# The second feed-forward projection as seven half-size products per tile

### What is the reference?

```python
def fake_quant_weight(w, bits=8):
    qmax = 2.0 ** (bits - 1) - 1
    scale = jnp.max(jnp.abs(w)) / qmax
    return jnp.clip(jnp.round(w / scale), -qmax - 1, qmax) * scale

def qat_lora_linear(x, W, b, A, B):
    base = jnp.einsum('bsi,oi->bso', x, fake_quant_weight(W)) + b
    return base + 2.0 * jnp.einsum('bsr,or->bso', jnp.einsum('bsi,ri->bsr', x, A), B)

x = _layernorm(x + attention(x))                       # x: 8 x 8192 x 1024, d = 1024
h = jax.nn.gelu(qat_lora_linear(x, W_fc, b_fc, A_fc, B_fc), approximate=False)     # f = 4096
x = _layernorm(x + qat_lora_linear(h, W_proj, b_proj, A_proj, B_proj))
```

### Which lines change?

The 512 tokens of a tile, the 4096 terms of the contraction and the 1024 outputs are each cut in two, and the four quarter products of y are formed from seven products of half size, as Strassen's method does. A product has 32 matmuls: 2 groups of 128 tokens with 16 steps of contraction each, and 512 outputs. Two of the products take h as it is, and for five VectorE forms a sum or a difference of two quarters of `h_sb` in one of two buffers `cb`. VectorE adds each product, scaled, to one or two quarters of the residual tile. The seven weight factors (two quarters of the weight and five sums) are formed at the end of the rounding in pass 1 and stored to memory as 14 pieces of 1 MB. In pass 2 the pieces of the second projection are read again for every tile, through eight buffers `piece` in place of the four of `WpjT`, on SyncE's queue; the residual rows are loaded behind them, and the biases are added to all four groups of a tile together. The PSUM banks of the h stage and of the products are taken from one ring.

```diff
+KH = NFC // 2
+NPC = 8
...
+PRODUCTS = [
+    (3, [(0, 1, 1), (1, 1, 1)]),
+    (4, [(0, 0, 1), (1, 0, 1)]),
+    (1, [(0, 1, 1), (0, 0, -1)]),
+    (2, [(0, 0, 1), (1, 1, 1)]),
+    (6, [(0, 0, 1)]),
+    (0, [(1, 0, 1), (1, 1, -1)]),
+    (5, [(1, 1, 1)]),
+]
+NP = len(PRODUCTS)
+NUPD = 2 * sum(len(u) for _, u in PRODUCTS)
+COMBOS = [((0, 0), (0, 1), 1), ((0, 0), (1, 1), 1), ((0, 1), (1, 1), -1), ((1, 0), (1, 1), 1),
+          ((1, 0), (0, 0), -1)]
+NCB = len(COMBOS)
...
-    wpq_d = nc.dram_tensor("wpq", [FF, D], BF16, kind="Internal").ap()
+    wpq_d = nc.dram_tensor("wpq", [NP, 2, 128, KH // 2 * 512], BF16, kind="Internal").ap()
...
-    qo = [sb1(f"qo{i}", [128, 1024], BF16) for i in range(2)]
+    qo = sb1("qo", [128, 9 * 512], BF16)
...
     x1_fm = sb2("x1_fm", [128, 8 * T1], BF16)
-    WpjT = [sb2(f"WpjT{i}", [128, 8 * D], BF16) for i in range(4)]
+    piece = [sb2(f"piece{i}", [128, KH // 2 * 512], BF16) for i in range(NPC)]
+    cb = [sb2(f"cb{i}", [128, KH * 256], BF16) for i in range(2)]
...
     R2 = lambda k, gr: rows2[:, 4 * k + gr % 4:4 * k + gr % 4 + 1]
-    pFF = [s2.enter_context(nc.psum_tensor(f"pF{i}", [128, 1024], F32)) for i in range(2)]
-    pF = lambda n: pFF[n % 4 // 2][:, n % 2 * 512:n % 2 * 512 + 512]
-    pP = [s2.enter_context(nc.psum_tensor(f"pP{i}", [128, 1024], F32)) for i in range(2)]
+    pB = [s2.enter_context(nc.psum_tensor(f"pB{i}", [128, 512], F32)) for i in range(8)]
+    pF = lambda n: pB[(n + 2) % 4]
+    pM = lambda p, s: pB[(2 * p + 4) % 8 + s]
...
     def sync_prog(e):
...
+                    quantised(e)
                     sp_x1T(e, 0)
                 if n == NSLOT:
-                    load_wpj(e, 0)
+                    for q in range(2):
+                        load_piece(e, q)
                 if c == NCH - 1 and s == 4:
                     e.wait_ge(p_o, NCH)
-                    load_wpj(e, 1)
+                    for q in range(2, 4):
+                        load_piece(e, q)
...
+        for q in range(4, 6):
+            load_piece(e, q)
         e.wait_ge(p_wo, 2 * NCH)
-        load_wpj(e, 3)
-        pass1_done(e)
-        e.dma_start(out=bpb[:], in_=bproj_d.broadcast_to([128, D])).then_inc(d_bp, 16)
-        for gr in range(NCH):
-            sp_xr(e, gr)
-            if gr % CPT == CPT - 1:
-                sp_x1T(e, gr // CPT + 1)
+        for q in range(6, NPC):
+            load_piece(e, q)
+        for t in range(NT1):
+            sp_x1T(e, t + 1)
+            for q in range(2 * NP * t + NPC, 2 * NP * (t + 1) + NPC):
+                load_piece(e, q)
+            if t + 1 < NT1:
+                for ic in range(CPT):
+                    load_xr(e, CPT * (t + 1) + ic)
         gr = NCH - 1
...
+    def load_piece(e, q):
+        if q >= 2 * NP * NT1:
+            return
+        if q >= NPC:
+            p, hf = (q - NPC) // 2, q % 2
+            if hf == 0:
+                e.wait_ge(p_pc, p + 1)
+            else:
+                e.wait_ge(p_h2, 2 * p + 2)
+        e.dma_start(out=piece[q % NPC][:], in_=wpq_d[PRODUCTS[q // 2 % NP][0], q % 2]
+                    ).then_inc(d_pc[q % NPC], 16)
...
+            elif j % 2 == 1:
+                k = (j - 32) // 2
+                e.wait_ge(v_cq, NCB * (k + 1))
+                e.dma_start(out=wpq_d[:, k // (KH // 2), :, k % (KH // 2) * 512:
+                                      k % (KH // 2) * 512 + 512].transpose([1, 0, 2]),
+                            in_=qo[:, 512:8 * 512].rearrange("p (m x) -> p m x", x=512)
+                            ).then_inc(d_qs[0], 16)
             sp_ring(e, NJ + NB + j + NRING)
...
+            for p in range(NP):
+                pe_product(e, t, p)
+    def pe_product(e, t, p):
+        g = NP * t + p
+        if p == 0:
+            e.wait_ge(a_g, NFC * t + KH)
             if t == 0:
-                pe_y_first(e)
+                e.wait_ge(v_r1, 2 * NCH)
+        if p == 1:
+            e.wait_ge(a_g, NFC * (t + 1))
+        if p >= 2:
+            e.wait_ge(v_cb, NCB * t + p - 1)
+        for hf in range(2):
+            q = 2 * g + hf
+            if g < NP * NT1 - 1:
+                e.wait_ge(d_pc[q % NPC], 16 * (q // NPC + 1))
+            elif hf == 0:
+                for i in (q, q + 1):
+                    e.wait_ge(d_pc[i % NPC], 16 * (i // NPC + 1))
+                for s in range(2):
+                    for k in range(KH):
+                        mm = pe_term(e, t, p, s, k)
+                    mm.then_inc(p_h2, 1)
+            if g == NP * NT1 - 1:
                 continue
-            for ic in range(CPT):
-                gr = CPT * t + ic
-                e.wait_ge(v_r2, gr - 1)
-                for hf in range(2):
-                    for fc in range(NFC):
-                        if ic == 0 and hf == 0:
-                            e.wait_ge(a_g, NFC * t + fc + 1)
-                        mm = e.matmul(pP[gr % 2][:, hf * 512:hf * 512 + 512],
-                                      h_sb[:, fc * T1 + ic * 128:fc * T1 + ic * 128 + 128],
-                                      WpjT[fc // 8][:, fc % 8 * D + hf * 512:fc % 8 * D + hf * 512 + 512],
-                                      start=(fc == 0), stop=(fc == NFC - 1))
+            for s in range(2):
+                if hf == 0 and p >= 4:
+                    e.wait_ge(v_r2, last_upd(t, p - 4, s))
+                elif hf == 0 and p < 2 and t > 0:
+                    e.wait_ge(v_r2, last_upd(t - 1, p + 4, s))
+                for k in range(8 * hf, 8 * hf + 8):
+                    mm = pe_term(e, t, p, s, k)
+                if hf == 1:
                     mm.then_inc(p_h2, 1)
+            if hf == 0:
+                mm.then_inc(p_pc, 1)
+    def pe_term(e, t, p, s, k):
+        if p < 2:
+            fc = k + KH * p
+            a = h_sb[:, fc * T1 + 256 * p + 128 * s:fc * T1 + 256 * p + 128 * s + 128]
+        else:
+            a = cb[p % 2][:, k * 256 + 128 * s:k * 256 + 128 * s + 128]
+        w = piece[(2 * (NP * t + p) + k // 8) % NPC]
+        return e.matmul(pM(p, s)[:], a, w[:, k % 8 * 512:k % 8 * 512 + 512],
+                        start=(k == 0), stop=(k == KH - 1))
...
+        k, odd = (j - 32) // 2, j % 2
+        if j < 32:
+            if j >= 2:
+                e.wait_ge(d_qs[odd], 16 * (j // 2))
+            dst = halves(qo[:, odd * 1024:odd * 1024 + 1024])
+        else:
+            if odd == 0:
+                e.wait_ge(d_qs[0], 16 * (16 + k))
+                e.wait_ge(d_qs[1], 16 * 16)
+            dst = halves(qo[:])[:, 0:3:2, :] if odd else halves(qo[:])[:, 1:9:7, :]
+        e.scalar_tensor_tensor(dst, halves(wst[(NJ + NB + j) % NRING][:]), -MAGIC, halves(pS[:]),
                                OP.add, OP.add).then_inc(v_q, 1)
         e.wait_ge(v_q, j + 1)
...
-        e.tensor_scalar_mul(R2(1, gr), R2(0, gr), -1.0 / D).then_inc(v_var, 1)
-        e.wait_ge(v_var, 2 * gr + 1)
+        if j >= 32:
+            sums = ([(3, 1, 2, OP.add), (4, 8, 2, OP.subtract), (5, 0, 1, OP.subtract),
+                     (7, 0, 2, OP.add)] if odd else [(6, 1, 8, OP.add)])
+            for out, a, b, op in sums:
+                e.tensor_tensor(qo[:, out * 512:out * 512 + 512], qo[:, a * 512:a * 512 + 512],
+                                qo[:, b * 512:b * 512 + 512], op).then_inc(v_cq, 1)
...
+    def dve_combo(e, t, i):
+        if i == 0:
+            e.wait_ge(a_g, NFC * (t + 1))
+            if t == 0:
+                e.wait_ge(p_wo, 2 * NCH)
+        if i >= 2:
+            e.wait_ge(p_h2, 2 * (NP * t + i) + 2)
+        quarter = lambda hi, f: h_sb[:].rearrange("p (f i) -> p f i", i=T1)[
+            :, KH * f:KH * f + KH, 256 * hi:256 * hi + 256]
+        a, b, sign = COMBOS[i]
+        e.tensor_tensor(cb[i % 2][:].rearrange("p (f i) -> p f i", i=256), quarter(*a), quarter(*b),
+                        OP.add if sign > 0 else OP.subtract).then_inc(v_cb, 1)
+    def dve_update(e, t, p, s):
+        e.wait_ge(p_h2, 2 * (NP * t + p) + s + 1)
+        for u, (hi, col, sign) in enumerate(PRODUCTS[p][1]):
+            gr = CPT * t + 2 * hi + s
+            if p < 2:
+                e.wait_ge(g_xb, gr + 1)
+            if half_done(t, hi, col, s, p):
+                e.wait_ge(v_r2, half_done(t, hi, col, s, p))
+            last = half_done(t, hi, col, s) == upd_no(t, p, s, u)
+            xh = xr[gr % 4][:, col * 512:col * 512 + 512]
+            e.scalar_tensor_tensor(xh, pM(p, s)[:], svm[:, 1:2] if sign > 0 else svm[:, 2:3], xh,
+                                   OP.mult, OP.add, accum_out=R2(col, gr) if last else None
+                                   ).then_inc(v_r2, 1)
...
-        for gr in range(NCH - 1):
-            if gr % CPT == 0 and gr > 0:
-                dve_norm(e, gr - 1)
-            dve_r2(e, gr)
-            if gr % CPT != CPT - 1:
-                dve_norm(e, gr)
-        dve_last(e)
+        for t in range(NT1):
+            for i in range(2):
+                dve_combo(e, t, i)
+            if t == 0:
+                pass1_done(e)
```

(104 more changed lines are left out.)

141 lines of the change are left out of this document (62 added, 79 removed).

### What does the profiler show before the change?

How to read it: one execution, slowest core, us unless ns; L and a number is a source line. 1 busy time by engine, 2 the same in 40 slices (tenths; PEclk the granted TensorE clock), 3 DMA queues, 4 the chain that set the end, 5 groups by cost and what they waited for, 6 DMA issues and landing times.

```text
span 2870.7 us, 40929 instructions; the slowest of 8 cores (2853.1 to 2870.7 us)
## 1 busy us (share of the span) xinstructions
PE 2810.8 (98%) x14470; PEld 1326.4 (46%) x14470; DVE 908.9 (32%) x1820; ACT 933.0 (33%) x1587; POOL 479.2 (17%) x437
## 2 busy tenths in 40 slices
PE   6999999999999899999999999999999999999999
PEld 2454545445445454444444444444444444444444
DVE  2677876666666553100100100101101001001001
ACT  2333333333333246133233142232232242332331
POOL 1211212332332221200100101101101101101001
PEclk9999999999999999999999999999999999999999
DMA  9999989999988967511311312212113113113101
GB/s 181 193 228 225 239 192 193 206 199 210 192 199 211 180 185 217 140 52 44 89 42 47 88 30 59 74 42 62 59 37 81 59 30 88 49 40 89 45 30 45
DMA packets 299383, 335.20 MB, mean 117 GB/s; under 512 B 209760, under 2 KB 231520, under 8 KB 298624
## 3 DMA queue, kind: packets, MB, share of 16 engines
q1 hardware_dynamic: 255904, 218.03, 31.6%
q0 software_dynamic: 43136, 114.27, 16.9%
q10 hardware_dynamic: 144, 0.26, 0.0%
HBM read 237.58 MB, written 100.66 MB: 118 GB/s over the span
## 4 chain that ended last, share of the span: by engine, by line
PE 92%; DMA 5%; DVE 1%; issue 1%; SPq 0%; ACT 0%; POOL 0%; DVEq 0%; ACTq 0%; POOLq 0%
PE pF L696 29%; PE pP L682 29%; PE pR L547 12%; PE pR L552 7%; PE pR L605 7%; DMA o2f<-ap 2%; PE pR L696 2%; PE pF L716 1%; DMA WvT<-wvT 1%; PE pP L716 1%; PE pA L593 1%; PE pA L590 1%; PE pS L581 1%; PE pA L564 1%; DMA wpq<-qo 1%
## 5 line engine op out<-in xcount | busy, mean ns | idle before, releaser
L696 PE MATMUL pF<-x_fm,WfcT 128*128 128x512 bf16 x3856 | 834.9, 379 | 0.0
L682 PE MATMUL pP<-WpjT,h_sb 128*128 128x512 bf16 x3840 | 831.2, 379 | 0.0
L696 PEld LDWEIGHTS pF<-x_fm,WfcT 128*128 128x128 bf16 x3856 | 377.2, 98 | 455.1 <-issue 0.4
L682 PEld LDWEIGHTS pP<-WpjT,h_sb 128*128 128x128 bf16 x3840 | 375.7, 98 | 453.1
L998 ACT ACTIVATE h_sb<-pF,bfc_sb,svm 128x512 bf16<-128x512 f32 x482 | 372.5, 777 | 407.1 <-PE pF L696 406.7
L525 POOL DMA_DIRECT2D y<-xr x63 | 36.1, 573 | 1499.0 <-DVE xr L919 1499.0
L1053 ACT ACTIVATE junk<-xr 128x1024 bf16<-128x1024 f32 x63 | 66.5, 1055 | 607.5 <-DVE xr L879 607.5
L917 DVE RECIPROCAL rows<-rows 128x1 f32<-128x1 f32 x63 | 10.3, 164 | 799.2 <-ACT rows L1070 799.2
L547 PE MATMUL pR<-x_fm,WqT 128*128 128x512 bf16 x1024 | 237.1, 381 | 24.6 <-ACT WqT L1076 24.6
L879 DVE SCALAR_TENSOR_TENSOR xr<-pP,svm,xr 128x1024 f32<-128x1024 f32 x61 | 78.3, 1284 | 565.2 <-PE pP L682 565.2
L605 PE MATMUL pR<-WoT,o2f 128*128 128x512 bf16 x1024 | 243.5, 381 | 8.6 <-DMA o2f<-ap 8.6
(11 more groups left out here) (104 smaller groups left out, 1922.2 us busy)
## 6 DMA issues: line engine op xcount, KB each, us to landing
xr<-x SPq DMA_DIRECT2D x64, 512.0 KB, 7.1
wst<-wfcT SPq DMA_DIRECT2D x64, 512.0 KB, 6.7
x1s<-xr POOLq DMA_DIRECT2D x64, 512.0 KB, 7.0
wst<-wprojT SPq DMA_DIRECT2D x64, 512.0 KB, 5.8
xr<-x1s SPq DMA_DIRECT2D x64, 512.0 KB, 3.6
y<-xr POOLq DMA_DIRECT2D x63, 512.0 KB, 3.0
x1b<-x1s POOLq DMA_DIRECT2D x16, 1024.0 KB, 9.1
x_fm<-xT POOLq DMA_DIRECT2D x15, 1024.0 KB, 19.8
```

What stands on the lines that cost most here:

```text
L682: mm = e.matmul(pP[gr % 2][:, hf * 512:hf * 512 + 512], h_sb[:, fc * T1 + ic * 128:fc * T1 + ic * 128 + 128], WpjT[fc // 8][:, fc % 8 * D ...
L696: mm = e.matmul(ph, WfcT[fc // 8][:, dc * 1024 + fc % 8 * 128:dc * 1024 + fc % 8 * 128 + 128], x1_fm[:, dc * T1:(dc + 1) * T1], start=(dc ...
```

### How fast was the old version?

| | before |
|---|---|
| profiled execution, its time | 2872.23 us |
| its span, slowest core | 2870.7 us |
| span, all cores | 2853.1 to 2870.7 us |
| granted TensorE clock, all cores | 0.995 to 0.998 |
| TensorE matmul busy | 2810.8 us (98%) |
| VectorE busy | 908.9 us (32%) |
| ScalarE busy | 933.0 us (33%) |
| GpSimd busy | 479.2 us (17%) |
| VectorE, 790 to 990 us | 134.19 us busy |
| VectorE, 990 to 1260 us | 83.78 us busy |
| DMA share, 790 to 990 us and 990 to 1260 us | 0.88 at 197 GB/s, 0.57 at 157 GB/s |
| DMA, the h stage of one tile (1556 to 1593 us) | share 0.00, 1 GB/s |
| DMA, the y stage of one tile (1500 to 1538 us) | share 0.35, 101 GB/s |
| matmuls of the second projection | 4096 (256 in each of 16 tiles) |

### What did the forecast say?

The prediction took TensorE to bound the kernel in pass 2. Its terms, the pass 2 saving and allowances for VectorE sums and updates, pass 1 and the end, summed as 2884.6 - 110.5 + 5 + 6 + 2 = 2787 us, range 2774 to 2815 us.

### What happened to the run time?

Run time went down by 1.4%.

| | before | after |
|---|---|---|
| median | 2884.55 us (4 runs) | 2842.35 us (4 runs, 2834.04 to 2854.14) |
| profiled execution, its time | 2872.23 us | 2840.74 us |
| its span, slowest core | 2870.7 us | 2839.2 us |
| span, all cores | 2853.1 to 2870.7 us | 2797.2 to 2839.2 us |
| granted TensorE clock, all cores | 0.995 to 0.998 | 0.983 to 0.989 |

The ratio to the kernel before is 0.9859, with a 95% interval of 0.9815 to 0.9904: faster by 1.4%, where 3.4% was forecast. The time is clearly lower, but by less than 2%, an outcome to which the forecast gave a chance of 0.04.

A forecast was written before the change was run, and what follows sets the result against it.

The forecast's parts named there:

- Pass 2 saves what was forecast: Pass 2, TensorE: 224 matmuls in place of 256 per tile, 6.9 us less per tile, 110.5 us less over 16 tiles.
- VectorE and DMA have room there, and I allow 6 us.: Pass 1: 80 sums of 512 columns at its end and larger stores were allowed 6 us on the total.
- the forecast's bound of 49 us: End of pass 1: 80 sums of 512 columns take up to 49 us of VectorE.
- The weight stream, expected to be hidden.: Pass 2: 14 pieces at 6.7 us are 94 us, under the 103.6 us of a new tile, so expected hidden.
- The sums and updates on VectorE, said to "just fit": Pass 2, third to fifth sums: two late updates (1.4 us) and a 4.9 us sum fit in 6.9 us, 0.5 us spare.
- At most 4.9 us for a sum, and 5 us allowed in all: Pass 2, VectorE: a 4096-column sum costs at most 4.9 us; a miss costs about 1.5 us per tile, 5 us allowed overall.
- The end of the kernel, 2 us more.: Kernel end: with two groups of rows left to finish, it costs about 2 us more.

### Why was the prediction wrong?

The forecast was 2787 us (2774 to 2815); the kernel took 2842.35 us. The direction was right, and the gain was 42 us of the 97 forecast.

- **The main cause of the outcome.** Pass 2 saves what was forecast: 6.9 us in each tile, 55.25 to 48.35 us, 110.5 us over 16 tiles. Most of this was lost again, the larger part of it in pass 1: VectorE had to write its next block into the one buffer out of which 896 KB were still being stored. On the slowest core it waited 54.7 us for such stores, TensorE waited 36.6 us behind it, and the second projection began 50.4 us later. A wait of 27.1 us in the first tile of pass 2 is the second loss. In the profiled executions the slowest core began the second projection at 1198.6 us in place of 1148.2 us (+50.4) and then needed 1640.6 us in place of 1722.5 us (-81.9): together -31.5 us, the difference of the spans. The 110.5 us less 50.4, 27.1 and 2.8 us (the longer end) are 30.2 us, within 1.3 us of that. Of the 50.4 us, 9.8 us were there at the last store ahead of the larger ones (709.1 against 699.3 us), so the larger stores did not cause them; 40.6 us came after it. With pass 1 put back as it was (which leaves wrong weight factors) and the weight stream held until the residual of the first tile had landed, the kernel took 2775.69 us, at the lower end of the range that was forecast.
- **Pass 1: "VectorE and DMA have room there, and I allow 6 us."** This step failed, and it is the largest miss: 6 us for what took 40.6 us on the slowest core and 33.6 us on the median one, counted from the last store ahead of the larger ones. The 80 sums do fit: they took 32.2 us in all, under the forecast's bound of 49 us. What was not costed is that the block of the next pair writes into the buffer whose 896 KB are still being stored. VectorE waited 32 to 55 us per core for those stores, at a DMA share of 0.98 over 700 to 1100 us; it had been 0.85 before the change, so the DMA had little room; TensorE waited behind it, with a granted clock of 0.95 against 0.99 over the same stretch. With all sums computed and only two of seven factors stored, 20.4 of the 27.0 us (median of the cores) were gone; with all bytes stored but each store cut so that the next block waits for a part alone, the kernel took 2803.3 us against 2830.9 us beside it.
- **The weight stream, expected to be hidden.** In the steady tiles it is, though not by the sum that was given: the forecast put 14 pieces of 6.7 us one behind the other, 94 us, into a tile of 103.6 us. A piece took 7.7 us (median to landing), which makes 107.8 us in a row; the pieces overlap, and the pattern of 55.25 and 48.35 us has no gap. The step failed in the first tile. There the stream, with the transpose of the next tile, slowed two other transfers, the last store of pass 1 and the first load of the residual: the last of the four bias additions began 40.4 us after that store went out, and TensorE waited 27.1 us for the third of the five sums of a tile, which stands behind them. With the stream and the transpose of the next tile held back until the residual had landed, they held up nothing and that wait fell to 7.2 us (median).
- **The sums and updates on VectorE, said to "just fit".** The forecast looked at deadlines within a steady tile, where 6.9 us less 1.4 and 4.9 us leave 0.6 us and not the 0.5 us it says. It missed that the change moves the first need of VectorE in the first tile from after 256 matmuls to after four products, 27.6 us in, because the eight PSUM banks held a whole tile's y before and hold four products now. The 7 us of waiting that stay with the stream held are VectorE's updates and the third sum behind the last bias addition.
- **At most 4.9 us for a sum, and 5 us allowed in all.** The bound held; a sum took 2.28 us and no later tile waits for one, so the 5 us were not needed there.
- **The end of the kernel, 2 us more.** It cost 2.8 us: from the last matmul to the end of the span 6.7 us before (2864.0 to 2870.7), 9.5 us after (2829.7 to 2839.2).

The Trainium skill, "DMA: Bandwidth & Descriptors", section "Queues, rings and completion order", says that each DMA engine takes its queue rows in turn, a packet at a time. The trace of the first tile agrees as far as it shows this: the residual load was issued on ScalarE's queue, apart from the pieces on SyncE's, and still took 12.4 us to its first group and 22.9 us to its last, against 7.2 and 10.0 us with the pieces held back.

The forecast also took one core's time for the metric. The kernel's time is that of the slowest of eight cores: the median core began the second projection 27.0 us later, but the slowest one 50.4 us later, as the waits for stores ranged from 32 to 55 us, and as that core was 9.8 us late before them.

### What carries over to other kernels?

When a change makes a store larger, look at who writes the buffer next: here the cost was the landing time on a busy DMA less the time until that write (27.2 less 8.3 us, and VectorE stood idle for 19.1 us), and it stopped the writer and every engine that waits for what the writer does later. Look at the first iteration of a pipeline by itself; a resource that held a whole tile and now holds four sevenths of one shows there first. A new stream that is hidden in the steady state can still slow a small transfer that stands on the chain at a boundary; one wait that lets the small transfer go first made the rest of the kernel 18.8 us shorter here.

### What did the runs show of the hardware?

- A `tensor_tensor` of 4096 bf16 columns, both operands in on-chip memory, took 2.28 us (0.56 ns a column); an addition of 1024 fp32 columns with one operand in PSUM took 1.217 us (1.19 ns).
- After TensorE had stood idle for 17.5 us, its next 16 matmuls of 512 columns took 5.49 us, where 16 take 3.45 us at a granted clock of 1.00. Within the stop of 27 us in the first tile of pass 2 the granted clock read 0.50, the lower level of 1.2 GHz. So a wait costs somewhat more than its length; with the two losses removed the granted clock of the cores went from 0.983 to 0.989 up to 0.993 to 0.997.
- The DMA engines moved 421 GB/s at a share of 1.02 with pieces in 8 KB rows in flight (1230 to 1240 us), and 191 GB/s at a share of 0.98 in pass 1, where transposes and 1 KB rows are in the mix. At both, transfers landed late (a 512 KB load after up to 22.9 us, an 896 KB store after up to 27.2 us): in this kernel the share, and not the GB/s, told of it.
